# A turn of graph-attention visits in rotated order, with the edges' one-hot matrices built by ScalarE

**Profiler page.** The page is one execution under the profiler, slowest core; times in us unless marked ns, Lnnn a source line. Parts: engine busy times, 40 slices in busy tenths (PEclk is TensorE's granted clock), DMA queues, the critical chain, the costliest instruction groups (busy, mean ns, idle before and its releaser), DMA issues.

```text
span 1820.3 us, 27573 instructions
## 1 busy us (share of the span) xinstructions
PE 1643.6 (90%) x8989; PEld 1162.4 (64%) x9033; DVE 1310.6 (72%) x3739; ACT 440.5 (24%) x760; POOL 466.1 (26%) x466
## 2 busy tenths in 40 slices
PE   3948999999999999997879999998999999999997
PEld 2625666666666666664467877776667676676764
DVE  6655887787787788885637768677777676776864
ACT  0104444444444444441221121111010000000000
POOL 0028666666766666640000000000000000000000
PEclk9979999999999999998899999998999999999999
DMA  5024333333333333322210000132122111101131
GB/s 183 0 77 113 103 104 100 102 101 103 96 92 101 102 99 105 105 72 106 80 47 26 13 26 13 72 112 106 52 93 77 52 55 69 48 30 52 39 108 43
DMA packets 51846, 140.09 MB, mean 77 GB/s; under 512 B 14492, under 2 KB 18076, under 8 KB 51808
## 3 DMA queue, kind: packets, MB, share of 16 engines
q1 hardware_dynamic: 30688, 75.95, 12.3%
q0 software_dynamic: 21120, 63.66, 12.1%
HBM read 127.22 MB, written 12.35 MB: 77 GB/s over the span
## 4 chain that ended last, share of the span: by engine, by line
PE 47%; DVE 2%; PEld 1%; issue 1%; ACT 1%; DVEq 0%; PEldq 0%; DMA 0%; ACTq 0%; SPq 0%
PE ps L1468 14%; PE ps L1450 14%; PE ps L1413 11%; PE ps L1435 3%; PE ps L1385 2%; PE ps L1459 1%; PE ps L1422 1%; DVE arena L1164 1%; DVE arena L1172 1%; PEld ps L1450 1%; PE ps L1394 0%; PEld ps L1435 0%; ACT arena L615 0%; DVE xs L1030 0%; DVE xs L1190 0%
## 5 line engine op out<-in xcount | busy, mean ns | idle before, releaser
L508 POOL DMA_INDIRECT slot<-xl_rows,arena x176 | 205.2, 1166 | 51.1 <-issue 46.8
L1450 PE MATMUL ps<-arena,slot 128*128 (+1 forms) x960 | 212.7, 383 | 2.9 <-ACT arena L666 2.9
L1468 PE MATMUL ps<-slot,arena 128*128 128x512 f32 x480 | 210.1, 596 | 5.6 <-DVE arena L1184 3.2
L508 POOL DMA_INDIRECT arena<-xl_rows,arena x176 | 201.9, 1147 | 49.7 <-issue 45.2
L575 ACT ACTIVATE arena<-ps 128x512 bf16<-128x512 f32 x352 | 181.6, 604 | 126.8 <-PE ps L1316 126.8
L1450 PEld LDWEIGHTS ps<-arena,slot 128*128 128x128 f32 x960 | 183.4, 192 | 28.6 <-issue 3.7
L1334 PE MATMUL ps<-arena 128*128 128x260 f32 x704 | 180.9, 400 | 19.7 <-DVE arena L949 19.7
L1164 DVE SCALAR_TENSOR_TENSOR arena<-arena 128x128 f32<-128x128 f32 x640 | 171.5, 345 | 12.2 <-DMA arena<-comp_rows 8.3
L1334 PEld LDWEIGHTS ps<-arena 128*128 128x128 f32 x704 | 130.7, 195 | 60.2 <-DVE arena L949 41.5
L1468 PEld LDWEIGHTS ps<-slot,arena 128*128 128x128 f32 x480 | 91.7, 191 | 115.4 <-issue 111.3
L1172 DVE SCALAR_TENSOR_TENSOR arena<-arena 128x128 f32<-128x128 f32 x480 | 136.8, 347 | 8.9
(11 more groups left out here) (241 smaller groups left out, 2355.6 us busy)
## 6 DMA issues: line engine op xcount, KB each, us to landing
arena<-comp_rows SPq DMA_DIRECT2D x40, 576.5 KB, 3.7
arena<-in_dst SPq DMA_DIRECT2D x44, 512.0 KB, 4.2
slot<-in_down_t POOLq DMA_DIRECT2D x3, 2048.0 KB, 8.7
slot<-in_up POOLq DMA_DIRECT2D x3, 2048.0 KB, 8.2
comp_rows<-arena SPq DMA_DIRECT2D x10, 576.5 KB, 2.9
xs<-in_x SPq DMA_DIRECT2D x4, 1024.0 KB, 10.6
out<-xs SPq DMA_DIRECT2D x4, 1024.0 KB
arena<-xl_rows,arena POOLq DMA_INDIRECT x176
```

The source lines that it names most:

```text
L508: pool.indirect_dma_start(gath[u][:, t, :], None, xl_dram[:, :], bass.IndirectOffsetOnAxis(ap=idx[u][:, t:t + 1], axis=0)).then_inc(g_in[u ...
L1450: last = pe.matmul(banks(6, 2)[:, j * GT:(j + 1) * GT], dn_s[q][:, k, j * P:(j + 1) * P], hg[:, k, :], start=(k == 0), stop=(k == KD - 1))
L1468: last = pe.matmul(banks(2 + 2 * i + n), v_t[:, b, i * P:(i + 1) * P], up_s[q][:, b, n * 512:(n + 1) * 512], start=(b == 0), stop=(b == EB ...
```

**Timings so far.**

| what | value |
|---|---|
| time, median of 3 runs | 1817.01 us (1816.35 to 1817.02) |
| the profiled execution's own time | 1822.24 us |
| its span in the profile | 1820.3 us |
| busy over the span: TensorE matmuls | 1643.6 us (90%) |
| VectorE | 1310.6 us (72%) |
| ScalarE | 440.5 us (24%) |
| GpSimd | 466.1 us (26%) |
| paces of GpSimd (line 504), two to a visit | 88 |

**Reference program.**

```python
n = x.shape[0]                                # 1250 nodes, 40000 edges sorted by dst
x = rms_norm(layernorm(x)) * rms_w @ W_down   # 1024 -> 256
src, dst = with_self_loops(src, dst)
xl, xr = (x @ Wl).reshape(n, 4, 64), (x @ Wr).reshape(n, 4, 64)
msg = xl[src] + xr[dst]
act = where(msg > 0, msg, 0.2 * msg)
e = einsum('ehd,hd->eh', act, att)
m = segment_max(e, dst, n)
p = exp(e - m[dst])
denom = segment_sum(p, dst, n)
out = segment_sum((p / denom[dst])[..., None] * xl[src], dst, n)
x1 = x_in + out.reshape(n, 256) @ W_up
...                                           # then an MLP and 2048 routed experts on layernorm(x1)
```

**Modification.**

- The message work of a visit (destinations, sources, the linear part of the scores) moves one step ahead: in `both`, TensorE now runs the scores of `at`, the exponents of `before`, then the four pairs of score rows of `at` with the messages of `after` between them, and last the sums of `before`.
- VectorE's order in a step becomes: exponents and weighing of `before`, masked rows and maxima of `at`, mask of `after`, sums of `before`, one-hots of `then`.
- The edges' one-hot matrices (`oh_e`) are built by ScalarE, behind the next visit's relu: eight `Abs` of the distance to the destination's column, then one `Relu` of one minus that over all 1024 columns. VectorE stores the negated column for it.
- The source products become transposes (`is_transpose=True`).
- Score rows are read from 32 partitions each instead of 128, in another order; the exponents go to the third row bank; some buffers are doubled (`e_row`, `m_s`) or made four (`oh_d`, `dcol_c`).

The helper that hands each engine its visits passes a fourth argument `then`; the signatures of SyncE and GpSimd follow. The diff without semaphores' declarations and these signatures:

```diff
@@ -154,22 +155,22 @@
...
         oh_e = [carve(T * P).rearrange("p (t n) -> p t n", t=T) for _ in range(2)]
-        oh_d = [carve(CH, BF16) for _ in range(2)]
+        oh_d = [carve(CH, BF16) for _ in range(U)]
         mask = carve(CH, BF16)
...
         idx = [carve(T, I32) for _ in range(U)]
-        e_row = carve(WJ)
+        e_row = [carve(WJ) for _ in range(2)]
         e_row_b = carve(WJ, BF16)
...
         fold = carve(HEADS * HT * P, BF16).rearrange("p (h n) -> p h n", h=HEADS)
-        dcol_c = [carve(T) for _ in range(2)]
+        dcol_c = [carve(T) for _ in range(U)]
         z_e = carve(T * HEADS)
...
         m_d = carve(HEADS)
-        m_s = carve(HEADS)
+        m_s = [carve(HEADS) for _ in range(2)]
...
@@ -364,16 +368,19 @@
...
                 at += [Visit(u, U * i + U + u, i + 1) for u in range(n)]
+                at += [None] * (2 if n == 0 else 0)
                 for u in range(U if n else U - 1):
-                    both(at[u + 1], at[u], at[u + 2] if u + 2 < len(at) else None)
+                    both(at[u + 1], at[u], at[u + 2], at[u + 3])
                 return at[U - 1]
-            front(Visit(0, 0, 0), Visit(1, 1, 0))
+            front(Visit(0, 0, 0), Visit(1, 1, 0), Visit(2, 2, 0))
             with eng.Fori(0, later) as i:
-                turn(i, 2)
+                turn(i, 3)
             last(turn(later, 0))
...
@@ -565,38 +573,59 @@
...
-            def act_scores(v):
+            def act_scores(par, v):
                 act.wait_ge(e_ps, v + 1)
                 act.activation(e_row_b, ps[:, 4, 0:WJ], ACT.Copy)
-                act.activation(e_row, ps[:, 4, 0:WJ], ACT.Copy).then_inc(e_copied, 1)
+                act.activation(e_row[par], ps[:, 4, 0:WJ], ACT.Copy).then_inc(e_copied, 1)
+            def act_rows(v):
                 act.wait_ge(fold_done, v + 1)
                 for k in range(2 * HEADS):
+                    i, j = k // NJ, k % NJ
+                    rows = score_r[:, j // 2, :].rearrange("p (h f n) -> p h f n", h=HEADS, f=2)[:, 2 * i:2 * i + 2, j % 2, :]
                     act.wait_ge(bc_ps, 8 * v + k + 1)
-                    act.activation(score_r[:, k // HEADS, (k % HEADS) * HT * P:(k % HEADS + 1) * HT * P], banks(ROW_BANK[k % 3]), ACT.Copy)\
+                    act.activation(rows, banks(ROW_BANK[k % 3]).rearrange("p (h n) -> p h n", h=2), ACT.Copy)\
                         .then_inc(bc_copied, 1)
-            def act_factor(v):
+            def act_factor(par, v):
                 act.wait_ge(m_ready, v + 1)
-                act.activation(m_s, m_d, ACT.Exp).then_inc(ms_ready, 1)
+                act.activation(m_s[par], m_d, ACT.Exp).then_inc(ms_ready, 1)
...
-            def act_front(at, after):
+            def act_edge_hots(at):
+                act.wait_ge(dcol_ready, at.v + 1)
+                act.wait_ge(ohe_free, at.v + 1)
+                hots = oh_e[at.par]
+                for t in range(T):
+                    act.activation(hots[:, t, :], iota_row[:], ACT.Abs, bias=dcol_c[at.u][:, t:t + 1])
+                act.drain()
+                act.activation(hots, hots, ACT.Relu, scale=-1.0, bias=one_act[:]).then_inc(ohe_ready, 1)
+            def act_front(at, after, then):
                 act_relu(at.v, 0)
                 act_relu(at.v, 1)
-                act_scores(at.v)
-            def act_both(at, before, after):
-                act_relu(at.v, 0)
-                act_factor(before.v)
-                act_relu(at.v, 1)
+                act_scores(at.par, at.v)
+                act_rows(at.v)
+                act_relu(after.v, 0)
+                act_relu(after.v, 1)
+                act_edge_hots(at)
+            def act_both(at, before, after, then):
+                act_scores(at.par, at.v)
+                act_factor(before.par, before.v)
                 act_weights(before.v)
-                act_scores(at.v)
+                act_rows(at.v)
+                if after is not None:
+                    act_relu(after.v, 0)
+                    act_relu(after.v, 1)
+                act_edge_hots(at)
             def act_last(at):
-                act_factor(at.v)
+                act_factor(at.par, at.v)
                 act_weights(at.v)
...
@@ -907,10 +937,11 @@
...
                 dve.wait_ge(drow_in, 16 * v + 16)
-                dve.tensor_scalar(oh_d[par], drow, win_node[:, bass.ds(w, 1)], None, ALU.is_equal)
+                dve.tensor_scalar(oh_d[at.u], drow, win_node[:, bass.ds(w, 1)], None, ALU.is_equal)
                 dve.tensor_scalar(xr_w[par].rearrange("p s n -> p (s n)"), xr3[:, bass.ds(w, 1), :, :].rearrange("p o s n -> p (o s n)"),
                                   1.0, None, ALU.mult).then_inc(ohd_ready, 1)
-                dve.tensor_scalar(dcol_c[par], dcol[:, bass.ds(c, T)], win_base[:, bass.ds(w, 1)], None, ALU.subtract)
+                dve.tensor_scalar(dcol_c[at.u], dcol[:, bass.ds(c, T)], win_base[:, bass.ds(w, 1)], -1.0, ALU.subtract, ALU.mult)\
+                    .then_inc(dcol_ready, 1)
                 dve.drain()
...
@@ -938,7 +969,7 @@
...
                 dve.tensor_scalar(z_e.rearrange("p (j f h) -> p f j h", j=NJ, f=TJ),
-                                  ps[:, 7, SUMS:SUMS + EH].rearrange("p (f j h) -> p f j h", f=TJ, j=NJ), 80.0, None, ALU.min)\
+                                  ps[:, ROW_BANK[2], 0:EH].rearrange("p (f j h) -> p f j h", f=TJ, j=NJ), 80.0, None, ALU.min)\
                     .then_inc(z_ready, 1)
...
@@ -951,55 +982,52 @@
...
-            def dve_mask(par, v):
-                dve.tensor_scalar(mask, oh_d[par], -1.0, BIG, ALU.add, ALU.mult)
+            def dve_mask(u):
+                dve.tensor_scalar(mask, oh_d[u], -1.0, BIG, ALU.add, ALU.mult)
             def dve_mask_rows(v):
-                for b in range(2):
-                    dve.wait_ge(bc_copied, 8 * v + HEADS * (b + 1))
-                    rows = score_r[:, b, :].rearrange("p (h n) -> p h n", h=HEADS)
-                    dve.tensor_tensor(rows, rows, mask[:, b * HT * P:(b + 1) * HT * P].rearrange("p (h n) -> p h n", h=1)
-                                      .broadcast_to((P, HEADS, HT * P)), ALU.add)
+                for i in range(2):
+                    dve.wait_ge(bc_copied, 8 * v + HEADS * (i + 1))
+                    rows = score_r.rearrange("p b (h n) -> p b h n", h=HEADS)[:, :, 2 * i:2 * i + 2, :]
+                    dve.tensor_tensor(rows, rows, mask.rearrange("p (b h n) -> p b h n", b=2, h=1)
+                                      .broadcast_to((P, 2, 2, HT * P)), ALU.add)
...
                 dve.wait_ge(ms_ready, v + 1)
-                dve.tensor_tensor(av, av, m_s.rearrange("p (h o) -> p h o", o=1).broadcast_to((P, HEADS, SLOT)), ALU.mult)
+                dve.tensor_tensor(av, av, m_s[at.par].rearrange("p (h o) -> p h o", o=1).broadcast_to((P, HEADS, SLOT)), ALU.mult)
                 dve.drain()
                 dve.wait_ge(sc_ps, v + 1)
+                dve.sem_inc(ohe_free, 1)
                 dve.tensor_tensor(av, av, ps[:, 7, 0:HEADS * SLOT].rearrange("p (h s) -> p h s", h=HEADS), ALU.add)
...
-            def dve_edge_hots(par):
-                for t in range(T):
-                    last = dve.tensor_scalar(oh_e[par][:, t, :], iota_row[:], dcol_c[par][:, t:t + 1], None, ALU.is_equal)
-            def dve_front(at, after):
+            def dve_front(at, after, then):
                 dve_one_hots(at)
-                dve_mask(at.par, at.v)
-                dve_edge_hots(at.par)
+                dve_mask(at.u)
                 dve_one_hots(after)
-            def dve_both(at, before, after):
-                if before.w is None:
-                    before.load_window(dve)
-                dve_mask_rows(before.v)
-                dve_maxima(before)
+                dve_mask_rows(at.v)
+                dve_maxima(at)
+                dve_mask(after.u)
+                dve_one_hots(then)
+            def dve_both(at, before, after, then):
+                for x in (before, at):
+                    if x.w is None:
+                        x.load_window(dve)
                 dve_exponents(before.v)
...
                 dve_weigh(before.u, before.v, 1)
-                dve_mask(at.par, at.v)
-                dve_edge_hots(at.par)
-                if after is not None:
-                    dve_one_hots(after)
-                if at.w is None:
-                    at.load_window(dve)
-                dve_sums(before)
-            def dve_last(at):
                 dve_mask_rows(at.v)
                 dve_maxima(at)
+                if after is not None:
+                    dve_mask(after.u)
+                dve_sums(before)
+                if then is not None:
+                    dve_one_hots(then)
+            def dve_last(at):
                 dve_exponents(at.v)
...
@@ -1263,29 +1291,27 @@
...
-            def pe_destinations(par, at):
+            def pe_destinations(at, b):
                 v = at.v
-                for b in range(2):
-                    if b == 0:
```

(114 more changed lines are left out.)

**After the run.** The edit cost 3.0% of the run time.

The changed kernel takes 1871.84 us (median of 4 runs, 1870.97 to 1873.12) against 1817.01 us in the same session: 54.8 us more, a ratio of 1.030 (95% interval 1.028 to 1.032). Over 44 visits that is 1.25 us a visit, where 1.2 us less had been forecast.

The account below looks back on a forecast made before the run. VectorE's loop, with TensorE nearly as busy, was taken to bound each visit: 15.88 - 1.68 = 14.2 us, plus about 1.1 us new wait, given as 14.7 us; 1.2 us less over 44 visits, 52 us: 1765 us, range 1718 to 1815 us.

Parts of the forecast that it names:

- VectorE's loop becomes shorter by the eight compares, 1.68 us: VectorE, each visit: the eight one-hot builds move to ScalarE, taking the loop from 15.88 to 14.2 us.
- The 0.6 us wait before the exponents goes: VectorE before line 940: its 0.6 us wait for TensorE's exponents disappears, since they are done long before.
- TensorE saves 1.6 us a visit by transposing the sources: TensorE's source products: as transposes they cost 2.14 us a visit instead of 3.73 us, 1.6 us less.
- The wait for the score rows' copies costs 1.1 us: VectorE, mid-visit: a new wait of about 1.1 us, as ScalarE copies the score rows only after the weights.
- ScalarE's new work, 3.4 us, lies off the chain: ScalarE, idle half the visit, takes the one-hot builds behind the relu, some 3.4 us, off the chain.
- The strongest way to the other side, 1843 us: Copies held back further or ScalarE the limit: 0.6 us more per visit, 1843 us; chance of slower by over 0.2%: 0.11.

**Why the prediction was wrong.**

The main cause of the slowdown: the change took 73.9 us of compares from VectorE, and 72.7 us of idle time came in their place, in which VectorE's sequencer loads the window and chunk numbers into registers. The compares had hidden these loads; without them they stand bare in the loop that sets the visit. So this saving did not pay for what the new order costs, a wait of VectorE for ScalarE's copies that grew from 36.8 to 106.2 us. With VectorE's register loads alone moved to a place where VectorE waits anyhow, the kernel took 1781.0 us instead of 1871.8 us: 91 us less, more than the 55 us that the change had lost against 1817.0 us. Of these, 60.0 us stood where the compares had been, and 23.7 us before the exponents.

Point by point:

- *VectorE's loop becomes shorter by the eight compares, 1.68 us.* This is the step that failed. The compares went, and in their place came 72.7 us of idle time in 42 visits, 1.73 us each, before the one-hots. Ahead of the change the trace shows no such wait at this place. The forecast subtracted busy time from a stretch whose busy time was covering something else; the function that builds the one-hots begins with two register loads in the kernel before too, and once a turn a load stood bare before the sums there, 0.96 us.
- *The 0.6 us wait before the exponents goes.* The wait for TensorE went, 29.2 us in all, but in 22 of 44 visits VectorE now waits there for loads of window numbers, 32.1 us in all, 1.46 us each. These too are register loads, but not ones that the compares had covered: with the compares put back on VectorE 31.7 us remained. Against them 18 us of idle time before the sums are gone, which the forecast had not counted.
- *TensorE saves 1.6 us a visit by transposing the sources.* The size was right: 2.19 us measured, 2.14 us forecast, from 3.73 us. It did not shorten the visit, since TensorE waits for VectorE's one-hots, 3.5 us a visit.
- *Nothing was said of TensorE's clock.* This term was missing. Behind 3.2 us without work the granted clock was 0.50, and the destinations' products took 494 ns on average instead of 378. With 44 products that do no useful work put into that gap, and the loads still bare, they took 380 ns and the kernel 1839.1 us, 33 us less. The page "TensorE: Matmul & The Clock Gate" of the Trainium skill (Part 1) calls the throttled state the default that activity releases; the rows agree.
- *The wait for the score rows' copies costs 1.1 us.* It grew by 69.4 us / 44 = 1.6 us a visit, from 36.8 to 106.2 us. The clock is most of the difference: with such filling products alone it was 69.5 us, and with the loads moved and the filling together 74.6 us, 0.9 us a visit more than before the change. So the forecast's size about held where the clock was up.
- *ScalarE's new work, 3.4 us, lies off the chain.* Right: 3.6 us measured, and ScalarE still stands 196.2 us, 4.5 us a visit, waiting for VectorE's exponents. With that work taken from it again (the compares on VectorE, the order still rotated) the kernel did not become faster but took 1909.2 us.
- *The strongest way to the other side, 1843 us* (copies held back by VectorE's longer tail before the exponents and by messages between the rows) named the right path. The tail is longer: in one visit 4.5 us from the maximum, at 413.25 us, to the end of the destinations' inputs, at 417.75 us. With the compares put back in the new order, so that the one-hots' loads are hidden again, the copies' wait is 125.9 us and the kernel 92 us slower than before the change; what was not seen is that the loads would take the place of the compares in this tail.

The sum: against the forecast of 1765 us the kernel was 107 us slower. VectorE's waits give it by parts: 73 us of loads where the compares had been, 29 before the exponents (26 that were to go and 3 more), 21 before the masked rows beyond the 48 forecast, less 18 before the sums, 105 us in all. The profiled executions differ by 48.8 and not 54.8 us, so this holds to some 6 us. With the loads covered and the clock kept up the kernel took 1763.8 us, a ratio of 0.969 to the kernel before, where 0.971 had been forecast. That it comes so close is partly chance: in that run the loads before the exponents are moved too, and filling products were added, neither of which the forecast had.

What stays open: the compares moved alone, and the register loads moved alone, were not tried in the kernel before. So it is not known what the kernel before would gain from its own bare loads, nor whether the order would cost the same 92 us with the compares already gone.

**What to carry to other kernels.**

Before work is taken from an engine, look at what the engine's sequencer does behind it. In this kernel two register loads cost VectorE nothing while queued compares were running, and 1.73 us a visit once these were gone. If work moves away, move the loads to a place where the engine waits for another one anyhow. And a stretch in which TensorE newly waits can cost twice, once as idle time and once in slower products behind it (494 ns in place of 378 here), so the granted clock belongs into the sum.

**What the runs showed that was not expected.**

- A load of one number into a register of VectorE is 0.306 us in the trace, and two of them with their register instructions cost 1.7 us of the engine's time when nothing covers them.
- TensorE's clock fell to 0.50 behind some 3.2 us without work. Behind 1.7 us without work (with the loads moved) it stayed up in some visits and fell a little later in others: six products took 1.47 us at 430.20 and again at 431.92 us, but 1.62 and then 2.69 us at 444.42 and 446.51 us.
- Extra products that do no useful work made the kernel faster, by 33 us with bare loads (44 of them a visit) and by about 1.2 points of the time with covered ones (22 a visit).
